# Attention of a vision layer as one stream of slots, with queries and keys spread by DMA

## The chip, the core and the metric

The kernel runs on one core of a Trainium2 chip. The metric is the device time of one launch in microseconds (us). TensorE is called PE, VectorE DVE, ScalarE ACT, GpSimd POOL and SyncE SP. SP issues nearly all DMAs.

## The reference

Four batches of 512 tokens pass through a gated token layer, get one class token in front (513 rows of 256), then differential attention and a mixture of experts, each with a residual:

```python
h = concat(cls_tok, relu(x @ W0.T) * (x @ W1.T) @ Wo.T)           # [4, 513, 256]
n = layernorm(h)                                                  # 16 heads of size 16
a1, a2 = causal_softmax(n@Wq1, n@Wk1), causal_softmax(n@Wq2, n@Wk2)
h = h + normalise_heads((a1 - lam * a2) @ (n @ Wv)) @ Wc
h = h + experts(layernorm(h))   # 64 experts, 8 of them for each token, and a shared one
```

## The kernel before

Two blocks follow each other. The second (router, pages of rows for the experts, expert loop, sum) is untouched. The first holds the token layer and the attention, and is what changes.

A batch has 16 heads. A head's 512 rows are cut into four row tiles, and one row tile of one head is a **slot**: 64 slots a batch, s = 4 n + i. In a slot PE makes the two causal score tiles of row tile i (`scores`: i + 1 column tiles each, f32r, with a bf16 matmul that adds the mask, L996 and L998). DVE takes the row maximum (L765), ACT the exponential with its sums (L521, tile `pr`). Later DVE combines the two softmaxes (`coefs` L687 and L689, then L776), PE transposes the result (`turn`, L1008), DVE or ACT copies the transposes out (`att_t`, L760 or L507), and PE multiplies them with the values (`values`, L1023, i + 1 products of 32 columns). When a head's four tiles stand in the one PSUM bank `YB`, DVE scales them into `yraw` (`take_y`, L697), and only then may the next head's first product overwrite the bank: `values` waits for `y_sb`.

Each queue runs its slots in a fixed order. The lags are constants: in slot s the combination of slot s - 4 (`L_ATT`), the transposes of s - 5 (`L_TURN`), the products of s - 7 (`L_PV`). A function `schedule` puts the work of other stages, in **pieces**, into half slots: `x`, `gu`, `to`, `xh`, `qk`, `qkt` (token layer, layer norm, query and key projections of the next batch), `v` (values of this batch), `yt`, `pc` (output projection of the batch before), `tt`, `tv`, `ty` (the class of row 513, whose softmax is called the tail). A piece is some PE matmuls, then an eviction by ACT or DVE, or by ACT and then DVE.

The scores take a head's queries and keys spread over the 128 partitions (`q4`, `k4`, the f32 value split into a high and a low f32r part). Before, a **repartition** piece `rp` does this on PE: two 512-column matmuls with a selection matrix for the queries, two for the keys (L916), then two ACT copies (L474) and a DVE copy (L643). It runs twice a head, ahead of the head that needs it.

At a batch's end the pipeline runs empty for seven slots while `tail_scores` makes the tail's scores; then the next batch starts. Batches 1 and 2 share one hardware loop.

The expert block needs 192 empty pages of 128 rows in DRAM; SP writes them in the prologue as eight DMAs from one SBUF tile (L331).

Of the kernel before, what the change touches and what calls it, by code (L numbers as in the profile page):

```python
# [6 lines left out]
ALU = mybir.AluOpType  # L7
# [20 lines left out]
def vit_layer(nc, x, cls_tok, W0, W1, Wo, Wq1, Wq2, Wk1, Wk2, Wv, Wc, lq1, lk1, lq2, lk2,  # L28
# [41 lines left out]
    ys = nc.dram_tensor("y_rows", [YR, D], F32, kind="Internal").ap()  # L70

# [11 lines left out]
    with ExitStack() as ctx:  # L83
# [3 lines left out]
        def sem(name):  # L87
# [8 lines left out]
        sel = sb("sel", [P, 2, 2, HG, P], F32R)  # L96
# [10 lines left out]
        lam_in = sb("lam_in", [P, 4, H, HS])  # L107
# [32 lines left out]
        rc = sb("rc", [P, 2, 2, NQ])  # L140
# [14 lines left out]
        lt = sb("lt", [TC, 1])  # L155
# [14 lines left out]
            qk_ps hi_sb lo_sb qkt_ps qkt_hi qkt_lo qblk_sb v_ps v_sb rp_ps rpq_sb rpk_sb  # L170
            ts_ps tmax_sb texp_sb tcopy_sb tstep tatt_sb tt_ps tt_sb tv_ps tm_sb ty_ps ty_sb
# [4 lines left out]
         qk_ps, hi_sb, lo_sb, qkt_ps, qkt_hi, qkt_lo, qblk_sb, v_ps, v_sb, rp_ps, rpq_sb, rpk_sb,  # L176
         ts_ps, tmax_sb, texp_sb, tcopy_sb, tstep, tatt_sb, tt_ps, tt_sb, tv_ps, tm_sb, ty_ps, ty_sb,
# [5 lines left out]
        TP = 4  # L183
        YB = 6
        BG = 7
# [4 lines left out]
        L_ATT, L_TURN, L_PV = NQ, NQ + 1, NQ + 3  # L190
        last_slot = SLOTS - 1 + L_PV

        TAIL_SLOT = SLOTS + NQ - 1

        PACE = 0.9

        NORM_Y = 3
# [4 lines left out]
        w1_raw = flat[:, EC * D:2 * EC * D].rearrange("p (c d) -> p c d", c=EC)  # L202
        wo_raw = flat[:, 2 * EC * D:2 * EC * D + DC * DE].rearrange("p (c d) -> p c d", c=DC)
# [19 lines left out]
        def schedule(first, last):  # L223


            at = [[] for _ in range(2 * (last_slot + 1))]
            for n in range(1, H):
                at[2 * (NQ * n - 3) + 1].append(("rp", 2 * n, 0))
                at[2 * (NQ * n - 2)].append(("rp", 2 * n + 1, 0))
            free = [2 * sl + half for sl in range(TAIL_SLOT) for half in range(2)  # L230
                    if (sl % NQ, half) in ((0, 0), (0, 1), (1, 0), (2, 1)) and (sl < SLOTS or half == 1)]

# [11 lines left out]
            for kind, i, t, share, first_half in todo:  # L244
                if kind == "xh":

                    first_half = stats_from + 2 * NQ
# [4 lines left out]
                if kind == "to":  # L252
                    stats_from = k
# [816 lines left out]

    NTI = PAGES
# [774 lines left out]
```

## Time and profile before

| | us |
|---|---|
| median of 3 runs | 1537.26 (1532.58 to 1547.69) |
| profiled execution, its time | 1542.45 |
| its span | 1540.5 |
| PE, DVE, ACT, POOL busy | 1209.7, 921.9, 760.2, 422.8 |
| first score matmul | 86.84 |
| second batch's first score matmul | 299.68 |
| last head taken to `yraw` | 925.07 |
| input of the expert block landed | 960.9 |

A busy time is the part of the stretch in which the engine ran at least one instruction. The clock is the one granted to TensorE, as a share of 2.4 GHz: at 0.5 it runs at 1.2 GHz, and values between are means over stretches at either level. The attention stage is the stretch from 86.8 to 930 us.

### The profile page before, as it was taken

To read this page: it belongs to the slowest core of one execution; us is meant where nothing else is said; L and a number is where in the kernel's file an instruction comes from. 1 tells how busy PE (TensorE), PEld (TensorE's weight loads), DVE (VectorE), ACT (ScalarE), POOL (GpSimd) and SP (SyncE) were. 2 spreads that over 40 slices of the span, in tenths; PEclk is the share of its full clock that TensorE was granted. 3 is DMA by queue.
4 is the path that set the end of the run, shared out by engine and by line. 5 is a ranking of instruction groups with operands and counts; after the bars stand their busy time and mean duration, and the time that the engine had idled before them with its cause. 6 is when DMAs were issued, how large, how long until landed. Compare 5 with 4: busy or idle time off the path is not lost. (4 is left out here: it accounts for less than half of the span.)

```text
span 1540.5 us, 23811 instructions
## 1 busy us (share of the span) xinstructions
PE 1209.7 (79%) x6408; PEld 923.9 (60%) x6408; DVE 921.9 (60%) x2560; ACT 760.2 (49%) x2127; POOL 422.8 (27%) x436
## 2 busy tenths in 40 slices
PE   6889989899999899988898994754153499978771
PEld 5556776666776677776666773533132387766661
DVE  4347775665767566767559772888801144456667
ACT  2156554465545474546456651243131377766671
POOL 0000110101111101111102111177775276655551
PEclk9889978898969898969899766587676799999996
DMA  9893000002000000000000003822224755666555
GB/s 219 272 351 128 22 8 1 1 1 69 11 5 1 2 15 1 15 1 1 1 14 1 1 1 104 267 98 109 106 109 137 235 166 177 181 219 188 188 164 195
DMA packets 121336, 145.78 MB, mean 95 GB/s; under 512 B 28922, under 2 KB 108417, under 8 KB 119182
## 3 DMA queue, kind: packets, MB, share of 16 engines
q1 hardware_dynamic: 103306, 107.74, 23.1%
q0 software_dynamic: 15616, 34.72, 6.2%
q10 hardware_dynamic: 2312, 2.10, 0.4%
q8 instruction: 45, 0.74, 0.2%
q14 instruction: 57, 0.47, 0.1%
HBM read 76.78 MB, written 76.07 MB: 99 GB/s over the span
## 5 line engine op out<-in xcount | busy, mean ns | idle before, releaser
L521 ACT ACTIVATE pr<-ps,negm 128x128 f32<-128x128 f32 (+3 forms) x512 | 265.7, 525 | 197.2 <-DVE negm L765 195.8
L765 DVE TENSOR_REDUCE negm<-ps 128x2 f32<-128x256 f32 (+3 forms) x256 | 209.5, 820 | 103.9 <-PE ps L998 103.6
L1317 POOL DMA_INDIRECT y_rows<-x2t x192 | 190.2, 991 | 142.1 <-ACT x2t L1391 74.1
L390 POOL TENSOR_TENSOR ysq<-y 128x512 f32<-128x512 f32 (+1 forms) x20 | 20.8, 1038 | 757.6 <-DVE y L715 757.6
L1023 PEld LDWEIGHTS ps<-v,att_t 128*128 128x128 f32 x1280 | 198.5, 220 | 47.1 <-issue 34.6
L1023 PE MATMUL ps<-v,att_t 128*128 128x32 f32 x1280 | 198.2, 290 | 19.2 <-DVE yraw L697 15.3
L996 PE MATMUL ps<-k,q 128*128 128x128 f32 (+3 forms) x512 | 194.8, 440 | 12.8 <-ACT q L474 4.9
L1310 POOL DMA_INDIRECT x_pages<-wres,slot x136 | 131.5, 967 | 66.2 <-issue 36.5
L1382 ACT COPY hsh<-wres 128x512 f32 x192 | 118.8, 619 | 62.6 <-issue 60.0
L1008 PE MATMUL ps<-ident,pr 128*128 128x128 f32 x640 | 133.5, 311 | 17.1 <-DVE pr L776 17.1
L1798 PE MATMUL ps<-hsh,hid 128*128 128x256 f32 x384 | 129.9, 421 | 16.4 <-DVE hid L1644 12.6
L776 DVE SCALAR_TENSOR_TENSOR pr<-pr,coef 128x128 f32<-128x128 f32 (+3 forms) x256 | 139.3, 545 | 2.3
L1785 PE MATMUL ps<-ident,x2t 128*128 128x128 f32 x384 | 81.9, 297 | 69.7 <-DMA x2t<-x_pages 69.5
L996 PEld LDWEIGHTS ps<-k,q 128*128 128x128 f32 x512 | 112.1, 221 | 38.2 <-issue 20.2
L1639 DVE COPY x2t<-ps 128x256 f32<-128x256 f32 x192 | 80.8, 421 | 81.9 <-PE ps L1785 78.6
L1785 PEld LDWEIGHTS ps<-ident,x2t 128*128 128x128 f32 x384 | 72.3, 199 | 94.5 <-issue 55.0
L998 PE MATMUL ps<-causal,identb 128*128 128x128 bf16 x512 | 123.8, 247 | 0.0
L1792 PE MATMUL ps<-x2t,hsh 128*128 128x128 f32 x768 | 123.0, 285 | 0.1
L1644 DVE TENSOR_TENSOR hid<-x2t 128x128 f32<-128x128 f32 x192 | 56.2, 293 | 106.5 <-ACT x2t L1387 98.5
L1008 PEld LDWEIGHTS ps<-ident,pr 128*128 128x128 f32 x640 | 96.5, 185 | 21.6 <-DVE pr L776 21.1
L1792 PEld LDWEIGHTS ps<-x2t,hsh 128*128 128x128 f32 x768 | 107.8, 203 | 0.6 <-DVE x2t L1639 0.5
L521 ACT ACTIVATION_READ_ACCUMULATOR pr<-ps,negm 128x1 f32 x512 | 101.5, 198 | 0.0
(267 smaller groups left out, 2069.6 us busy)
## 6 DMA issues: line engine op xcount, KB each, us to landing
x_pages<-empty_row SPq DMA_DIRECT2D x8, 3264.0 KB, 25.4
x2t<-x_pages SPq DMA_DIRECT2D x192, 128.5 KB
xraw<-in_x_dram SPq DMA_DIRECT2D x4, 2048.0 KB, 9.2
wres<-in_L_ffn_up_w_dram SPq DMA_DIRECT2D x8, 1024.0 KB, 11.9
wres<-in_L_ffn_down_w_dram SPq DMA_DIRECT2D x8, 1024.0 KB, 12.2
wsh<-y_rows SPq DMA_DIRECT2D x6, 1024.0 KB, 5.3
work<-y_rows SPq DMA_DIRECT2D x6, 1024.0 KB
wres<-y_rows SPq DMA_DIRECT2D x4, 1024.0 KB, 9.0
```

The source lines that it names most:

```text
L521: e = nc.scalar.activation(pr[:, n % 2, m, po[i]:po[i] + nk], score_view(i)[:, m, :], ACT.Exp, bias=negm[:, n % 2, i, m:m + 1], accum_out= ...
L765: nc.vector.tensor_reduce(negm[:, n % 2, i, :], score_view(i), AX_X, ALU.max, negate=True).then_inc(max_sb, 1)
L776: nc.vector.scalar_tensor_tensor(out=pr[:, n % 2, 0, cut], in0=pr[:, n % 2, 1, cut], scalar=coef[:, n % 2, i:i + 1], in1=pr[:, n % 2, 0, cut],
L996: nc.tensor.matmul(dst[:, m, :], q4[:, n % 2, m, P * i:P * (i + 1)], k4[:, n % 2, 0:nk], start=True, stop=False)
L998: last = nc.tensor.matmul(dst[:, m, P * i:nk], identb[:, :], causal[:, :], start=False, stop=True)
L1008: last = nc.tensor.transpose(ps[:, TP + c % 2, P * j:P * (j + 1)], pr[:, n % 2, 0, po[i] + P * j:po[i] + P * (j + 1)], ident[:, :])
L1023: last = nc.tensor.matmul(ps[:, YB, VD * i:VD * (i + 1)], att_t[:, po[i] + P * j:po[i] + P * (j + 1)], v[:, j, VD * n:VD * (n + 1)], start ...
L1310: nc.gpsimd.indirect_dma_start(xs[:, :], bass.IndirectOffsetOnAxis(slot[0:m, t, j:j + 1].bitcast(U32), 0), xc[0:m, k, j, :], None).then_in ...
L1317: nc.gpsimd.indirect_dma_start(ys[:, :], bass.IndirectOffsetOnAxis(xg[:, u, IDW:IDW + 1].bitcast(U32), 0), y[:, i % WB, :], None, bounds_c ...
L1785: last = nc.tensor.transpose(ps[:, u % 2, P * c:P * (c + 1)], xg[:, u, c:D:DC], ident[:, :])
L1792: last = nc.tensor.matmul(ps[:, 2 + u % 2, 0:P], wst[:, u % WB, I * c:I * (c + 1)], xgt[:, u % 2, c, :], start=(c == 0), stop=(c == DC - 1))
L1798: nc.tensor.matmul(ps[:, 4 + u % 2, 0:D], hid[:, u % 2, :], wst[:, u % WB, DC * I:WC], start=True, stop=True).then_inc(down_ps, 1)
```

## The change

Everything happens in the first block. There are 256 slots in one stream over all four batches, unrolled, with no draining between them; values are kept for two batches. The order inside a slot is the same on PE for all: scores, transposes, products, then at most one piece. On DVE: maximum, combination, transposes out, `take_y`, piece. The lags grow to 5, 7 and 9 slots; `take_y` runs 10 slots behind the scores (`L_Y`). The tail's scores become pieces (`so`, `ts`) in slots 8, 10 and 11 of the batch they belong to. The prologue computes batch 0's values in place of its tail.

The repartition leaves PE, ACT and DVE. After each `qk` piece SP writes the split queries or keys to a DRAM scratch in the head's order (`split_store`, four DMAs of 256 KB), and two heads ahead of its use a head's tiles are read back into one of three buffers (`head_load`, three DMAs, 512 KB together). The empty pages are written as 48 DMAs of 557 KB, one per head.

```diff
+    head_dram = nc.dram_tensor("head_scratch", [2, 2, NG, HG, 2, 4, HS, S], F32, kind="Internal").ap()
...
-        q4 = sb("q4", [P, 2, 2, S], F32R)
-        k4 = sb("k4", [P, 2, S], F32R)
-        v = sb("v", [P, NR, H * VD])
+        QB = 3
+        q4 = sb("q4", [P, QB, 2, S], F32R)
+        k4 = sb("k4", [P, QB, S], F32R)
+        v = sb("v", [P, 2, NR, H * VD])
...
+        PIECE_BANK = (1, 3, BG, BG)
+        FILLS = 48
-        L_ATT, L_TURN, L_PV = NQ, NQ + 1, NQ + 3
-        last_slot = SLOTS - 1 + L_PV
+        L_ATT, L_TURN, L_TAKE, L_PV, L_Y = NQ + 1, NQ + 3, NQ + 4, NQ + 5, NQ + 6
+        END = B * SLOTS + L_Y + NQ
...
+            early = [("x", c, 1) for c in range(DC)] + [("gu", k, 1) for k in range(GU)]
+            middle = [(kind, i, -1) for kind, i in projection_pieces] + [("to", i, 1) for i in range(NR)]
+            late = ([("xh", i, 1) for i in range(NR)] + [("qk", j, 1) for j in range(2)] + [("v", i, 1) for i in range(NR)]
+                    + [("qk", j, 1) for j in range(2, 2 * NG)] + [("qkt", 0, 1)])
+            tail = {2 * NQ: ("so", 0, 0), 2 * NQ + 2: ("ts", 0, 0), 2 * NQ + 3: ("ts", 1, 0)}
...
+            def split_store(b, j):
+                g, qk = divmod(j, 2)
+                sp.wait_ge(lo_sb, b * (2 * NG) + (j + 1))
...
+                for c in range(4):
+                    part = c // 2 if qk == 0 else c % 2
+                    sp.dma_start(head_dram[b % 2, qk, g, :, :, c, :, :].rearrange("j m d n -> (j m) d n"),
+                                 (qs, ks)[qk][:, part, g, 0:S].bitcast(F32)).then_inc(split_out[min(g, 1)], 16)
+            def head_load(n):
+                b, g, j = n // H, n % H // HG, n % HG
+                sp.wait_ge(split_out[min(g, 1)], 128 * (b + 1) if g == 0 else 64 * splits[1])
+                wait(sp, s_ps, NQ * (n - QB + 1))
+                for m in range(2):
+                    sp.dma_start(q4[4 * HS * m:4 * HS * (m + 1), n % QB, m, :].bitcast(F32),
+                                 head_dram[b % 2, 0, g, j, m].rearrange("c d n -> (c d) n")
+                                 ).then_inc(head_in[n % QB], 16)
+                sp.dma_start(k4[:, n % QB, :].bitcast(F32),
+                             head_dram[b % 2, 1, g, j].rearrange("m c d n -> (m c d) n")).then_inc(head_in[n % QB], 16)
...
-            for k in range(0, PAGES, PAGES // 8):
...
+            for sl in range(B * SLOTS):
+                if sl % NQ == 2 and sl // NQ < FILLS:
...
+                n = sl // NQ + QB - 1
+                if sl % NQ == 0 and QB <= n < B * H:
+                    head_load(n)
...
+                elif kind == "qk":
+                    split_store(t, i)
...
-            def batch(b, first, last):
...
-                    if s >= L_PV + NQ - 1 and (s - L_PV) % NQ == NQ - 1:
-                        take_y(b, (s - L_PV) // NQ)
...
+            for sl in range(END):
+                if sl < B * SLOTS:
+                    n, i = divmod(sl, NQ)
+                    dve.wait_ge(s_ps, sl + 1)
+                    nc.vector.tensor_reduce(negm[:, n % 2, i, :], score_view(i), AX_X, ALU.max, negate=True
+                                            ).then_inc(max_sb, 1)
+                c = sl - L_ATT
+                if 0 <= c < B * SLOTS:
+                    n, i = divmod(c, NQ)
+                    if i == 0:
+                        coefs(n)
...
+                c = sl - L_Y
+                if 0 <= c < B * SLOTS and c % NQ == NQ - 1:
+                    take_y(c // NQ)
+                if sl in piece_at:
+                    piece(*piece_at[sl], PIECE_BANK[sl % NQ])
...
+                if i == 0:
+                    pe.wait_ge(head_in[n % QB], 48 * (n // QB + 1))
...
+            def values(c):
+                (b, n), i = divmod(c // NQ, H), c % NQ
+                pe.wait_ge(attt_even if c % 2 == 0 else attt_odd, c // 2 + 1)
...
                 if i == 0:
-                    wait(pe, y_sb, b * H + n)
+                    wait(pe, y_sb, c // NQ)
...
+            for sl in range(END):
+                if sl < B * SLOTS:
+                    scores(sl)
+                if 0 <= sl - L_TURN < B * SLOTS:
+                    turn(sl - L_TURN)
+                if 0 <= sl - L_PV < B * SLOTS:
+                    values(sl - L_PV)
+                if sl in piece_at:
+                    run(*piece_at[sl], PIECE_BANK[sl % NQ])
```

The table from `hosted` puts these pieces into the slots with i = 0 of a batch, in order: x, gu, so, gu, yt, yt, pc, to, to, ty, none, none, none, qk, qk, qkt. Slots 43 to 59 hold the eight `qk` and the five `v` pieces.

The order on the queues changes at three places. First PE, at the product that waits for `take_y`. `ident,pr` are transposes, `v,att_t` products, `k,q` scores. Before, in the first batch:

```order
L1023 MATMUL ps<-v,att_t 128x32 [waits attt_odd]
L1023 MATMUL ps<-v,att_t 128x32 x3
L1008 MATMUL ps<-ident,pr 128x128 [waits attt_odd,att_sb]
L1008 MATMUL ps<-ident,pr 128x128
L851 MATMUL ps<-ident,xraw 128x128 [waits x_in,rpk_sb]
L851 MATMUL ps<-ident,xraw 128x128 x3
L996 MATMUL ps<-k,q 128x512 [waits rpq_sb,exp_sb]
L998 MATMUL ps<-causal,identb 128x128
L996 MATMUL ps<-k,q 128x512
L998 MATMUL ps<-causal,identb 128x128
L1023 MATMUL ps<-v,att_t 128x32 [waits y_sb,attt_even]
```

In the change, in the first batch:

```order
L948 MATMUL ps<-k,q 128x256 [waits exp_sb]
L950 MATMUL ps<-causal,identb 128x128
L948 MATMUL ps<-k,q 128x256
L950 MATMUL ps<-causal,identb 128x128
L960 MATMUL ps<-ident,pr 128x128 [waits attt_even,att_sb]
L960 MATMUL ps<-ident,pr 128x128 x2
L975 MATMUL ps<-v,att_t 128x32 [waits y_sb,attt_even]
```

The product that waits for `y_sb` stood behind the scores of row tile 3; it now stands behind the scores and transposes of a slot with row tile 1, and no repartition matmuls stand there.

Second DVE, at `take_y` (`yraw`), before:

```order
L765 TENSOR_REDUCE negm<-ps 128x2 [waits s_ps]
L643 CAST k<-ps 128x512 [waits s_ps,rp_ps]
L776 SCALAR_TENSOR_TENSOR pr<-pr,coef 128x384
L599 TENSOR_TENSOR hid_tok<-gate,ps 128x256 [waits to_ps,gate_sb]
L697 TENSOR_TENSOR yraw<-ps,rc 128x128 [waits pv_ps]
```

And in the change:

```order
L608 SCALAR_TENSOR_TENSOR ks<-ps,ks 128x512 [waits hi_sb]
L751 TENSOR_REDUCE negm<-ps 128x2 [waits s_ps]
L679 RECIPROCAL rc<-lsum 128x8 [waits y_sb,exp_sb]
L681 SCALAR_TENSOR_TENSOR coef<-lsum,neg_lam,rc 128x4 [waits coef_sb]
L760 SCALAR_TENSOR_TENSOR pr<-pr,coef 128x128 [waits coef_sb]
L689 TENSOR_TENSOR yraw<-ps,rc 128x128 [waits pv_ps]
```

`take_y` stood at the end of its slot, with the next slot's maximum (L765) behind it. It now stands behind the maximum of its own slot (L751), which waits for that slot's scores, and behind the coefficients and a combination.

Third SP in the change, in the prologue ahead of the first scores:

```order
L309 DMA h_scratch<-h 128x256 x4
L309 DMA h_scratch<-h 1x256
L321 DMA head_scratch<-qs 8x16x512 x4
L321 DMA head_scratch<-ks 8x16x512 x4
L329 DMA q<-head_scratch 64x512 x2
L332 DMA k<-head_scratch 128x512
```

The stores of the first group of heads, then the loads of three heads, stand where the empty pages stood.

## Rows read from the trace of the kernel before

**Rows 1.** Windows of the span: busy us and instructions by engine, TensorE clock, DMA share, GB/s
```profile
0.00:86.80 86.80, 65.64 (x250) 47.63 (x250) 31.32 (x116) 17.42 (x44) 5.09 (x21) 0.92 0.91 257
86.80:299.70 212.90, 193.00 (x1064) 144.84 (x1064) 143.86 (x322) 116.12 (x356) 17.18 (x10) 0.89 0.24 76
299.70:523.00 223.30, 205.00 (x1126) 154.24 (x1126) 147.26 (x329) 119.12 (x364) 21.19 (x12) 0.89 0.05 15
523.00:746.30 223.30, 204.80 (x1115) 153.24 (x1116) 144.82 (x322) 118.04 (x362) 21.12 (x12) 0.89 0.02 6
746.30:930.00 183.70, 162.43 (x911) 124.41 (x910) 133.38 (x285) 108.24 (x336) 21.57 (x12) 0.83 0.01 4
930.00:1540.50 610.50, 378.86 (x1946) 299.50 (x1946) 321.24 (x1186) 281.27 (x666) 336.62 (x370) 0.81 0.52 167
```

**Rows 2.** Waits of PE in 86.8 to 930 us: us in total, times, longest
```profile
PE ps L1008 <- DVE pr L776: 17.1, 36, 1.2
PE ps L1023 <- DVE yraw L697: 15.3, 29, 1.1
PE ps L996 <- ACT q L474: 4.9, 7, 1.1
PE ps L905 <- DVE k L643: 4.5, 4, 1.1
PE ps L916 <- ACT q L474: 3.7, 3, 1.2
```

**Rows 3.** Timeline of PE, full clock, then half clock: start, duration, instruction
```profile
206.19 0.70 PE L916 MATMUL ps<-qs,sel 128*128 128x512 f32 x2
...
206.73 0.34 PE L996 MATMUL ps<-k,q 128*128 128x384 f32 x1
...
218.46 1.20 PE L916 MATMUL ps<-qs,sel 128*128 128x512 f32 x2
...
219.46 0.52 PE L996 MATMUL ps<-k,q 128*128 128x384 f32 x1
```

**Rows 4.** Timeline of DVE and PE around one head's first slots
```profile
360.73 0.20 DVE L687 RECIPROCAL rc<-lsum 128x8 f32<-128x8 f32 x1
...
360.96 0.22 DVE L689 SCALAR_TENSOR_TENSOR coef<-lsum,neg_lam,rc 128x4 f32<-128x4 f32 x1
...
361.22 0.35 DVE L776 SCALAR_TENSOR_TENSOR pr<-pr,coef 128x128 f32<-128x128 f32 x1
...
361.22 0.23 PE L998 MATMUL ps<-causal,identb 128*128 128x128 bf16 x1
...
361.49 0.69 DVE L765 TENSOR_REDUCE negm<-ps 128x2 f32<-128x512 f32 x1
...
368.65 0.29 DVE L697 TENSOR_TENSOR yraw<-ps,rc 128x128 f32<-128x128 f32 x1 [0.33 <-PE ps L1023]
```

**Rows 5.** Timeline of PE, three transposes and what follows them
```profile
210.64 0.53 PE L1008 MATMUL ps<-ident,pr 128*128 128x128 f32 x3
210.92 0.31 PE L996 MATMUL ps<-k,q 128*128 128x128 f32 x1
```

**Rows 6.** Timeline of one projection piece's two evictions
```profile
64.60 0.60 ACT L450 ACTIVATE qs<-ps 128x512 fp32r<-128x512 f32 x1 [3.38 <-PE ps L890]
...
65.23 0.69 DVE L620 SCALAR_TENSOR_TENSOR qs<-ps,qs 128x512 fp32r<-128x512 f32 x1 [2.38 <-ACT qs L450]
```

**Rows 7.** Timeline and windows: two idle gaps of PE, and the clock after them
```profile
213.51 0.66 PE L881 MATMUL ps<-ident,xh 128*128 128x128 f32 x2 [2.02 <-DVE xh L663]
...
220.00:230.00 10.00, 9.28 (x43) 8.08 (x43) 6.14 (x12) 5.11 (x17) 0.00 (x0) 0.50 0.00 0
...
1450.00:1460.00 10.00, 7.12 (x44) 6.03 (x45) 6.06 (x17) 6.21 (x16) 5.11 (x7) 1.00 0.72 227
...
1455.61 0.51 PE L1785 MATMUL ps<-ident,x2t 128*128 128x128 f32 x2 [1.61 <-DMA x2t<-x_pages]
```

**Rows 8.** DMA issues: count, KB each, us to landing
```profile
xraw<-in_x_dram SPq DMA_DIRECT2D x4, 2048.0 KB, 9.2
```

More of the change, by code:

```diff
@@ new lines, in vit_layer @@
+        plan = hosted()
+        slot_of = {piece: sl for sl, piece in plan.items()}
+        piece_at = {}
+        for b in range(B):
+            for sl, (kind, i, dt) in plan.items():
+                if 0 <= b + dt < B:
+                    piece_at[SLOTS * b + sl] = (kind, i, b + dt)
+        norm_at = {SLOTS * b + slot_of[("xh", i, 1)] - 1: (b + 1, i) for b in range(B - 1) for i in range(NR)}
+        stats_done = slot_of[("to", NR - 1, 1)]
+        prologue = ([(k, i, 0) for k, i in token_pieces()] + [("qk", j, 0) for j in range(2 * NG)]
+                    + [("v", i, 0) for i in range(NR)])
@@ L346, in _ @@
+            for i in range(NR):
+                store(B - 1, i, pc_sb, o, o_dram, o_out)
             sp.wait_ge(h_out, 16 * NR * B)
             sp.wait_ge(o_out, 16 * NR * B)
-            sp.wait_ge(pages_out, 16 * 8)
+            sp.wait_ge(pages_out, 16 * FILLS)
         @block.gpsimd
@@ L1019, in values, with run @@
                 if i == 0:
-                    wait(pe, y_sb, b * H + n)
+                    wait(pe, y_sb, c // NQ)
                 for j in range(i + 1):
                     last = nc.tensor.matmul(ps[:, YB, VD * i:VD * (i + 1)], att_t[:, po[i] + P * j:po[i] + P * (j + 1)],
-                                            v[:, j, VD * n:VD * (n + 1)], start=(j == 0), stop=(j == i))
+                                            v[:, b % 2, j, VD * n:VD * (n + 1)], start=(j == 0), stop=(j == i))
                 last.then_inc(pv_ps, 1)
-            def run(kind, i, b, dt, bank):
-                bank_free(b, bank)
-                before[bank] = (kind, i, dt)
-                piece(kind, i, b + dt, bank)
-            def batch(b, first, last):
-                at = schedule(first, last)
-                for s in range(last_slot + 1):
-                    if s < SLOTS:
-                        scores(b, s)
-                    if s == TAIL_SLOT and not last:
-                        tail_scores(b + 1)
-                    for kind, i, dt in at[2 * s]:
-                        run(kind, i, b, dt, bank_of(2 * s))
-                    if s >= L_PV:
-                        values(b, s - L_PV)
-                    if s >= L_TURN and s - L_TURN < SLOTS:
-                        turn(b, s - L_TURN)
-                    for kind, i, dt in at[2 * s + 1]:
-                        run(kind, i, b, dt, bank_of(2 * s + 1))
+            def run(kind, i, t, bank):
+                if (kind, i) != ("ts", 1):
+                    bank_free(bank)
+                before[bank] = (kind, i, t)
+                piece(kind, i, t, bank)
             for k, (kind, i, t) in enumerate(prologue):
@@ L1059, in _ @@
                 pe.wait_ge(s2, v2)
-            tail_scores(0)
-            batch(0, True, False)
-            kind, i, dt = last_piece
-            with pe.Fori(1, B - 1) as b:
-                before[BG] = (kind, i, dt - 1)
-                batch(b, False, False)
-            before[BG] = (kind, i, dt - 1)
-            batch(B - 1, False, True)
+            for sl in range(END):
+                if sl < B * SLOTS:
+                    scores(sl)
[3 more added lines that the diff above has]
+                    values(sl - L_PV)
+                if sl in piece_at:
+                    run(*piece_at[sl], PIECE_BANK[sl % NQ])
             for k, (kind, i) in enumerate(projection_pieces):
-                run(kind, i, B - 1, 0, k % 4)
+                run(kind, i, B - 1, k % 4)
     NTI = PAGES
```

478 lines of the change are left out of this document (194 added, 284 removed).

## The prediction

> **What bounds the kernel now.** I read the windows by batch first [rows 1]. The attention stage, 86.8 to 930 us, is 843.2 us of the 1540.5 us span, and PE is busy in 193.00 + 205.00 + 204.80 + 162.43 = 765.2 us of it, 91%, against at most 147 of 223 us for DVE and 119 for ACT. So PE is the bound there, with 78 us idle. Its clock is 0.89 in three batches and 0.83 in the last: at levels of 1.0 and 0.5 that is about 22% of the time at 1.2 GHz. The waits of PE come next [rows 2]: the largest are for the combined softmax (17.1 us) and for `yraw` (15.3 us), and three lines wait 13.1 us together for the copies of the repartition. Then I looked at single instructions in the timeline for what the change removes and adds. The prologue and the 610.5 us after the attention [rows 1] run code that changes little or not at all.
>
> **Removed: the repartition matmuls.** From the start of a pair of L916 matmuls to the start of the next instruction it is 206.73 - 206.19 = 0.54 us at the full clock and 219.46 - 218.46 = 1.00 us at half [rows 3]. With 22% of the time at half, a pair costs 0.78 x 0.54 + 0.22 x 1.00 = 0.64 us, and 64 heads have 128 pairs, two of them ahead of the stage: 126 x 0.64 = **81 us of PE**. PE is the bound, so it is on the path. The copies on ACT and DVE go too; they lie beside PE's work and count only as waits.
>
> **Removed: waits.** The 4.9 + 4.5 + 3.7 us for repartition copies have nothing left to wait for. The transposes now run two slots behind the combination's own slot where they ran one behind, so the 17.1 us should go. The old 15.3 us wait for `yraw` is replaced by the new one below. Together **45.5 us**; the other 32 us of PE's idle time stay.
>
> **Added: a wait behind `take_y`.** A head's first product waits for `yraw` of the head before, as ever. But both now fall into the slot with row tile 1: `take_y` runs ten slots behind the scores of a head's last tile and the next head's first product nine behind its own. On DVE `take_y` stands behind the maximum of that very slot, which needs the scores that PE has just made. From the last mask matmul's start the maximum starts after 361.49 - 361.22 = 0.27 us and takes 0.69; reciprocal and coefficients take 0.23 and 0.26 from start to start; the combination 0.35; `take_y` 0.29 [rows 4]. Sum 2.09 us. PE in that time has the mask matmul, 0.23 us, and three transposes, 0.28 us to the next start [rows 5]: 0.51. It stands idle for **1.58 us, once a head**: 64 x 1.58 = 101 us. Behind the product waiting on PE are the slot's piece and the next slot's scores, so nothing fills the gap.
>
> It can be longer. Where the slot before (row tile 0) has a piece that DVE evicts, DVE comes late to the maximum. A query or key piece takes 0.60 us on ACT and then until 65.92 us on DVE, 1.3 us after its first eviction began [rows 6]; the scores of the next slot hide about 0.5 of that, so up to 0.8 more. By the table 9 of 16 slots with i = 0 have such a piece (gu twice, so, to twice, ty, qk twice, qkt), most of them lighter. I take 0.55 us for 9 x 4 heads, +20 us. The bounds of the new wait: 64 x 1.2 = 77 us (at half clock PE's own work in that time is longer) and 64 x 2.4 = 154 us (a late DVE each time). I take **121 us**, nearer the computed floor.
>
> **Added: a lower clock.** Two gaps show both outcomes [rows 7]. After 2.02 us idle at 213.5 us, in a stretch of transposes and short products, the clock is 0.50 and stays there through 220 to 230 us although PE is busy in 9.28 of 10 us. In the expert loop, where long matmuls fill the rest, 1.61 us idle leave the clock at 1.00 [rows 7]. The change takes 512-column matmuls out of each head and puts a gap of 1.6 us or more into each. The busy work that is left, 765.2 - 81 = 684 us at a mean clock of 0.88, becomes 708 us at 0.85, which I take: **+24 us**. Bounds: 0.91 gives 661 us, -23; 0.78 gives 772, +88.
>
> The Trainium skill, "TensorE: Matmul & The Clock Gate", section "A second HAM failure mode: psum-queue depth-cycling", says that short idle times of PE between groups of matmuls, when a PSUM bank is cycled, make the clock swing between its levels. By that rule the clock term would lie at its upper bound; the second gap of rows 7 speaks against it, the first for it.
>
> **Transfers.** A head's load is issued two heads, 8 slots, ahead, some 26 us at the present pace of 843.2/256 = 3.3 us a slot. An input load of 2048 KB lands in 9.2 us [rows 8], and a head's 512 KB need at most that. In slots 43 to 59 eight times 1 MB are stored, beside some 2 MB of head loads and 2 MB of empty pages: 12 MB at 2 MB in 9.2 us are 55 us, and the 17 slots last 56. That holds, without much to spare, and the rate includes a landing time that queued transfers share. I cost it at 0. SP also has each head's load ahead of the slot's own stores, so no late piece holds it back by more than a slot.
>
> **Prologue and ends.** Ahead of the first scores the tail's scores and two repartitions go; five value pieces and two serial DMA trips come, with the trips beside six projection and five value pieces. A trip costs under 9.2 us by rows 8. Between -6 and +8 us; I take 0. The batch boundaries save the little idle time that PE has there, the last drain is two slots longer: 0.
>
> **Sum.** -81 - 45.5 + 121 + 24 = +18.5 us. Against the profiled execution's own time, 1542.45 us, that is 1561. The median of the runs is 1537.26, 5.2 lower, so I predict **1556 us**: a little slower. A run of this kernel cannot tell a change under 1%, 15 us, from none.
>
> **Rivals.**
>
> *PE's work decides and the wait stays short (faster).* PE is 91% busy and loses 81 us of work and 45.5 us of waits, which is sure. If DVE is mostly on time, the new wait is near 101 us less what half clock hides, some 90, and with the clock at 0.90 (669 us, -15): -81 - 45.5 + 90 - 15 = -51, 1486 us. For it: DVE is busy in under 147 of 223 us and loses the key copies, and every slot now has a dense piece to keep the clock. Against: the first gap of rows 7, and nine DVE pieces ahead of the gap. It decides if the clock term and the late DVE together stay under 25 us. Chance 0.33.
>
> *The clock falls at most gaps.* Clock 0.80 in the stage: 684 x 0.88/0.80 = 752 us, +68. With the other terms -5.5: +62, 1600 us. For it: the slots with layer norm and tail pieces (some 10 of 64) and the last batch's second half, which has no pieces, are as thin as the stretch around 213 us. By the rule of the Trainium skill named above the time would come out here. Chance 0.18.
>
> *Loads come late.* If the burst of stores delays the first loads of each next batch by ten us or more beyond their 26 us lead, at three batches and for two or three heads each, that is 30 to 60 us on top: about 1600 us. The profile has no DRAM round trip of this kind. Chance 0.07.
>
> *My forecast,* with its own range of 1535 to 1580: chance 0.42, of which a third is within 1%.
>
> So faster by over 1% 0.31 (the first rival, nearly whole), within 1% 0.21, slower 0.48. The range takes the first rival down to 1480 (wait 90, clock 0.91) and the clock's bound of 0.78 with the wait as summed: 1556 - 24 + 88 = 1620, and a little for late loads: **1480 to 1630**.
>
> **What would show it.** In the profile after: PE's wait for `yraw` at the product line, 64 times (before 29 times) with a mean of 1.9 us, 121 us in sum; if it is under 60 us, the main step is wrong. Waits for the combination nearly gone. PE busy in the stage about 708 us and idle about 150. The clock of the stage near 0.85. Scores waiting for `head_in` (a DMA as releaser) in none or few heads. First scores at 80 to 95 us. The stage after the attention 610 us long within 3 us. A stage under 800 us, or PE waiting for DMA by tens of us, would make the prediction wrong.

## The result, and the profile after

| | us |
|---|---|
| changed kernel, median of 4 runs | 1621.59 (1617.04 to 1624.79) |
| kernel before, median of 4 runs | 1536.56 (1532.58 to 1547.69) |
| ratio after/before, 95% interval | 1.0545 (1.0501 to 1.059) |
| profiled execution, its time and span | 1624.79, 1623.2 |

Some executions run in a slower state at a lower clock; of all runs in this document one did, 1490.46 us of the kernel with `take_y` one slot earlier, which is in that kernel's median and not in its ratio.

The change costs 85 us, where 19 to 20 were forecast. The windows of the changed kernel answer to [rows 1]. Columns: start and end, length, then busy us and instructions of PE, PEld, DVE, ACT, POOL, then TensorE's granted clock, DMA share, GB/s.

```profile
0.00:87.90 87.90, 67.87 (x234) 45.47 (x234) 26.28 (x81) 18.35 (x45) 5.09 (x21) 0.84 0.53 140
87.90:320.00 232.10, 188.92 (x907) 138.41 (x907) 125.16 (x285) 92.69 (x310) 17.11 (x10) 0.74 0.43 136
320.00:550.00 230.00, 201.27 (x1045) 150.04 (x1046) 133.17 (x295) 100.40 (x329) 21.04 (x12) 0.81 0.39 123
550.00:780.00 230.00, 198.02 (x1023) 147.31 (x1023) 133.03 (x308) 98.93 (x326) 18.13 (x11) 0.80 0.36 112
780.00:1015.00 235.00, 202.41 (x1000) 167.32 (x999) 141.84 (x319) 97.53 (x333) 24.33 (x13) 0.62 0.18 55
87.90:1015.00 927.10, 790.62 (x3972) 603.08 (x3972) 533.20 (x1204) 389.55 (x1296) 80.61 (x46) 0.74 0.34 106
1015.00:1623.20 608.20, 376.41 (x1946) 296.59 (x1946) 321.43 (x1186) 281.58 (x666) 336.58 (x370) 0.81 0.52 167
```

The stretches before and after the attention stage are as long as they were (87.9 for 86.8 us, 608.2 for 610.5). The stage itself grew from 843.2 to 927.1 us. PE was busy in 765.2 us of it [rows 1] and is now busy in 790.6, although 240 of its 4212 matmul records of the stage are gone; it is idle in 136.5 us where it was in 78. The clock fell from about 0.88 to 0.74, and to 0.62 in the last quarter. So less work takes longer, because TensorE runs at 1.2 GHz more of the time: in 480 of 927.1 us, where it was 208 of 843.2.

The waits of PE in 87 to 1015 us (total us, times, longest) answer to [rows 2]:

```profile
PE ps L975 <- DVE yraw L689: 107.3, 61, 3.6
PE ps L948 <- DMA k<-head_scratch: 14.0, 1, 14.0
PE ps L960 <- DVE att_t L769: 3.6, 8, 1.0
PE ps L948 <- ACT pr L528: 2.8, 3, 1.3
```

The wait for `yraw`, 29 times 15.3 us in all before, is now met 61 times. One such wait in the timeline (start, duration, instruction, in brackets the idle time before it and what ended it), with the DVE work that PE waited for:

```profile
403.06 0.23 PE L950 MATMUL ps<-causal,identb 128*128 128x128 bf16 x1
...
403.12 0.50 PE L960 MATMUL ps<-ident,pr 128*128 128x128 f32 x3
403.33 0.69 DVE L751 TENSOR_REDUCE negm<-ps 128x2 f32<-128x512 f32 x1 [0.66 <-PE ps L950]
...
403.94 0.19 DVE L679 RECIPROCAL rc<-lsum 128x8 f32<-128x8 f32 x1
...
404.16 0.22 DVE L681 SCALAR_TENSOR_TENSOR coef<-lsum,neg_lam,rc 128x4 f32<-128x4 f32 x1
404.42 0.35 DVE L760 SCALAR_TENSOR_TENSOR pr<-pr,coef 128x128 f32<-128x128 f32 x1
...
404.69 0.28 DVE L689 TENSOR_TENSOR yraw<-ps,rc 128x128 f32<-128x128 f32 x1
...
405.12 0.60 PE L975 MATMUL ps<-v,att_t 128*128 128x32 f32 x2 [1.49 <-DVE yraw L689]
```

This is the chain of the prediction, link by link: maximum, reciprocal, coefficients, combination, then `yraw`; 1.49 us idle, where 1.58 were worked out. And the clock in the 4 us from a product that had waited, for four of the waits (3.32, 1.50, 1.49 and 1.19 us long), same columns as the windows above:

```profile
378.81:382.81 4.00, 4.00 (x11) 3.25 (x11) 0.00 (x0) 0.00 (x0) 0.00 (x0) 0.50 0.02 4
393.51:397.51 4.00, 4.00 (x27) 3.46 (x27) 1.23 (x2) 0.88 (x4) 0.00 (x0) 1.00 0.11 33
405.12:409.12 4.00, 4.00 (x13) 3.24 (x13) 0.00 (x0) 0.18 (x1) 0.00 (x0) 0.59 0.08 29
475.27:479.27 4.00, 4.00 (x20) 3.52 (x20) 3.49 (x8) 1.24 (x4) 1.04 (x1) 0.50 0.01 2
```

Read so for all 61, the clock is under 0.9 after 52 and at 1.00 after 9. That alone says little, for 28 of the 52 waits began at half clock already, as the fourth row's did, and 61% of all stretches of 4 us in this stage are under 0.9. The telling count is that of the 33 waits that began at the full clock: after 24 of them it fell within 4 us, after 9 it did not. In the kernel before all 29 waits for `yraw`, 0.53 us long on average, began at the full clock, and it fell after one.

### The profile page after: what moved, and what is told of

Its sections match the earlier page's. It is cut to its first block and busy times, and to the rows that moved or that the text cites. A ratio compares the mean times of both kernels' runs of the same rounds, so it can differ in the third digit from the quotient of the medians.

```text
span 1623.2 us, 22549 instructions
## 1 busy us (share of the span) xinstructions
PE 1234.9 (76%) x6152; PEld 945.1 (58%) x6152; DVE 880.9 (54%) x2471; ACT 689.5 (42%) x2007; POOL 422.3 (26%) x436
## 5 line engine op out<-in xcount | busy, mean ns | idle before, releaser
L751 DVE TENSOR_REDUCE negm<-ps 128x2 f32<-128x256 f32 (+3 forms) x256 | 209.9, 820 | 199.2 <-PE ps L950 198.5
L975 PE MATMUL ps<-v,att_t 128*128 128x32 f32 x1280 | 223.3, 314 | 107.3 <-DVE yraw L689 107.3
L975 PEld LDWEIGHTS ps<-v,att_t 128*128 128x128 f32 x1280 | 223.7, 252 | 125.0 <-issue 125.0
L948 PE MATMUL ps<-k,q 128*128 128x128 f32 (+3 forms) x512 | 241.3, 528 | 19.4 <-DMA k<-head_scratch 14.0
L948 PEld LDWEIGHTS ps<-k,q 128*128 128x128 f32 x512 | 132.5, 260 | 48.7 <-issue 34.2
L960 PE MATMUL ps<-ident,pr 128*128 128x128 f32 x640 | 152.2, 350 | 3.7 <-DVE att_t L769 3.6
L950 PE MATMUL ps<-causal,identb 128*128 128x128 bf16 x512 | 137.9, 273 | 0.0
L1717 PE MATMUL ps<-ident,x2t 128*128 128x128 f32 x384 | 82.1, 297 | 67.9 <-DMA x2t<-x_pages 67.6
L950 PEld LDWEIGHTS ps<-causal,identb 128*128 128x128 bf16 x512 | 60.1, 117 | 74.9 <-issue 57.9
```

Source lines behind the costliest of these rows:

```text
L751: nc.vector.tensor_reduce(negm[:, n % 2, i, :], score_view(i), AX_X, ALU.max, negate=True).then_inc(max_sb, 1)
L948: nc.tensor.matmul(dst[:, m, :], q4[:, n % QB, m, P * i:P * (i + 1)], k4[:, n % QB, 0:nk], start=True, stop=False)
L950: last = nc.tensor.matmul(dst[:, m, P * i:nk], identb[:, :], causal[:, :], start=False, stop=True)
L960: last = nc.tensor.transpose(ps[:, TP[c % 2], P * j:P * (j + 1)], pr[:, n % 2, 0, po[i] + P * j:po[i] + P * (j + 1)], ident[:, :])
L975: last = nc.tensor.matmul(ps[:, YB, VD * i:VD * (i + 1)], att_t[:, po[i] + P * j:po[i] + P * (j + 1)], v[:, b % 2, j, VD * n:VD * (n + 1)] ...
L1717: last = nc.tensor.transpose(ps[:, u % 2, P * c:P * (c + 1)], xg[:, u, c:D:DC], ident[:, :])
```

## The experiments

Theory A: each wait for `yraw` costs its own time and pulls the clock down behind it. Theory B: the clock fell because the 512-column matmuls of the repartition are gone, whatever the gaps. Theory C: the new transfers slow the work or come late. Ratios are to the kernel before, with 95% intervals.

**The wait taken away: `take_y` ahead of the maximum.** In DVE's slot:

```diff
+                c = sl - L_Y
+                if 0 <= c < B * SLOTS and c % NQ == NQ - 1:
+                    take_y(c // NQ)
                 if sl < B * SLOTS:
                     ...maximum, combination, copy...
-                c = sl - L_Y
-                if 0 <= c < B * SLOTS and c % NQ == NQ - 1:
-                    take_y(c // NQ)
```

> The changed kernel, with take_y of DVE moved ahead of the slot's maximum, nothing else. In the changed kernel PE waits 107 us for yraw in the attention stage, and the stage runs at a granted clock of 0.74 with 790 us busy. Theory A (the wait at each head costs its own time and also pulls the clock down): the wait goes (under 15 us) and the clock returns to 0.85 or more, busy about 700 us; 1622 - 100 - 80 = about 1440 us. Theory B (the clock fell because the 512-column repartition matmuls are gone, whatever the gaps): the wait goes, busy stays near 790 us, clock near 0.75; about 1520 us. Theory C (transfers slow the work): wait and clock hardly change the DMA part; 1520 us and a wait on head loads.

1494.78 us, ratio 0.9702 (0.9628 to 0.9776). The stage in its windows, and two of PE's waits:

```profile
85.70:889.50 803.80, 723.01 (x3972) 559.75 (x3972) 531.20 (x1204) 389.47 (x1296) 81.35 (x46) 0.81 0.39 123
```
```profile
PE ps L975 <- DVE yraw L689: 27.3, 27, 2.1
PE ps L960 <- DVE att_t L772: 17.7, 19, 2.3
```

The stage is 123 us shorter than in the changed kernel: 55.7 less idle, and 67.6 less busy time for the same 3972 records. The clock gives more than the wait itself. One move of three lines turns 5% slower into 3% faster. But a quarter of the wait is left, and the clock is 0.81, under theory A's 0.85 and under the 0.88 of the kernel before: the time lies between A's 1440 and B's 1520.

**The wait added alone, to the kernel before.** All repartition matmuls stay:

```diff
                         (combination)
+                    if s >= L_PV + NQ and (s - L_PV) % NQ == 0:
+                        take_y(b, (s - L_PV) // NQ - 1)
...
-                    if s >= L_PV + NQ - 1 and (s - L_PV) % NQ == NQ - 1:
-                        take_y(b, (s - L_PV) // NQ)
+                    if s == last_slot:
+                        take_y(b, H - 1)
```

> The kernel before, with take_y moved to where the changed kernel has it: one slot later, behind that slot's maximum and combination, in the slot in which PE makes the next head's first product. All repartition matmuls stay. PE should stand about 1.3 to 1.6 us idle once a head, 85 to 100 us in sum where it waited 15. Theory A (the gaps pull the clock down): the stage clock falls from 0.88 to about 0.78, some 80 us more of busy time; 1537 + 80 + 80 = about 1700 us. Theory B (the lost 512-column matmuls pull it down): the clock stays at 0.87 or more and only the wait is added; about 1610 us.

1708.11 us, ratio 1.1096 (1.1026 to 1.1166). The stage, and the wait:

```profile
86.80:1098.00 1011.20, 842.85 (x4212) 641.70 (x4212) 577.00 (x1258) 466.18 (x1417) 80.61 (x46) 0.80 0.07 21
```
```profile
PE ps L1025 <- DVE yraw L697: 139.2, 56, 3.4
```

The same 4212 records take 843 us where they took 765, and the clock goes from 0.88 to 0.80, with every 512-column matmul in place. Of the 56 waits 45 began at the full clock, and after 35 of these the next 4 us are under 0.9. The wait alone costs 90 us of idle time and 78 us of clock. It is longer here than in the changed kernel, 2.5 us on average against 1.76, so the 78 us are not the share of the gaps there. But a gap is enough to pull the clock down, without lost matmuls (B) and without heads going through DRAM (C); with the run before this one, neither B nor C can be the whole cause.

**The wait kept, but filled.** Seven dummy matmuls of 512 columns, whose results are overwritten (`fill` is the identity, read four times over), right before it; in this and the later diffs the reshaping of the bank is left out:

```diff
                 if i == 0:
+                    for _ in range(7 if c + L_PV < B * SLOTS else 0):
+                        nc.tensor.matmul(ps[:, 3, :], identb[:, :], fill, start=True, stop=True)
                     wait(pe, y_sb, c // NQ)
```

> The changed kernel, with seven dummy matmuls of 512 columns on PE right ahead of the wait for yraw, once a head, 1.5 us of work at the full clock; the wait itself and its length stay. The result of the dummies is overwritten. Theory A (idle gaps pull the clock down): the clock rises to 0.88 or more; the useful busy time falls by about 100 us while the dummies cost little since they fill the wait; about 1530 us. Theory B (density of the slots outside the gap): part of the clock comes back, as the dummies are 512-column matmuls as well, less than A; 1560 to 1600 us. If neither is right (transfers, something else): 1620 us or a little more, clock 0.75.

1519.17 us, ratio 0.9872 (0.9802 to 0.9943), where theory A said 1530 and B 1560 to 1600. The wait was expected to stay; most of it is gone.

```profile
85.40:911.00 825.60, 744.68 (x4406) 532.47 (x4406) 530.15 (x1204) 388.48 (x1296) 81.47 (x46) 0.92 0.38 120
```
```profile
PE ps L977 <- DVE yraw L690: 16.8, 24, 1.7
```

There are 434 dummies more, and the kernel is 102 us faster than the changed one. All the dummies (min, median, max in ns), and seven in a row in the timeline:

```profile
L974 PE MATMUL ps<-identb x434: 379/379/634, 106.3 to 887.1; 128*128 128x512 bf16 x145
...
106.33 1.67 PE L974 MATMUL ps<-identb 128*128 128x512 bf16 x7
```

From start to start they take (1.67 - 0.38)/6 = 0.215 us at the full clock, and about twice that in the fifth of them that ran at half; summed over the trace the 434 take about 115 us. The useful work is then 745 - 115 = 630 us, 160 less than in the changed kernel, and PE is idle in 80.9 us, 56 less. DVE's order and the chain behind `yraw` are as in the changed kernel. It is not a clean test of idleness alone, though: the dummies are dense work too, more of it (434 matmuls of 512 columns) than the repartition's 252. The next run puts dense work elsewhere.

**The gaps kept, the slots made denser.** One dummy in each slot, ahead of the piece.

```diff
+                if sl < B * SLOTS and piece_at.get(sl, (0, 0))[0:2] != ("ts", 1):
+                    bank_free(PIECE_BANK[sl % NQ])
+                    nc.tensor.matmul(ps[:, PIECE_BANK[sl % NQ], :], identb[:, :], fill, start=True, stop=True)
```

> The changed kernel, with one dummy matmul of 512 columns on PE in each of the 256 slots, ahead of the slot's piece, 0.22 us at the full clock, 0.43 at half; the gap at each head stays as it is. This puts back more long matmuls than the change took out (256 of 512 columns). Theory A (the gaps pull the clock down): the clock stays near 0.75 and the dummies cost 256 x 0.28 = 72 us; about 1690 us. Theory B (density): the clock returns to 0.85 or more, useful busy time falls by about 100 us, the dummies cost 60; about 1580 us.

1600.73 us, ratio 1.0426 (1.0339 to 1.0512).

```profile
87.70:983.70 896.00, 746.23 (x4224) 551.46 (x4224) 531.71 (x1204) 391.94 (x1296) 80.74 (x46) 0.85 0.35 110
```
```profile
PE ps L976 <- DVE yraw L690: 115.9, 62, 3.4
```

Theory A said 1690 and an unchanged clock, B 1580 and 0.85. The wait for `yraw` is whole (115.9 us), yet the clock rises from 0.74 to 0.85 and the kernel is 21 us faster with 252 matmuls more. So density counts too: A alone does not do.

How the two share the loss can be read from the stretches that TensorE spent at half clock. Over the attention stage of each trace:

| kernel | stretches | us at half clock in all | us each |
|---|---|---|---|
| before | 20 | 208 | 10 |
| before, wait added | 39 | 414 | 11 |
| changed | 37 | 480 | 13 |
| changed, `take_y` first | 21 | 306 | 15 |
| changed, wait filled | 23 | 127 | 6 |
| changed, one dummy in each slot | 40 | 261 | 7 |

The number of falls goes with the gaps: about 20 without the long waits, about 40 with them, and dummies outside the gaps leave it at 40. The time until the clock comes back goes with the density: one dummy in each slot halves it, and in the changed kernel, without the repartition's matmuls, it is 2 to 4 us longer than in the one before. So the loss of dense work seems to have a part as well, as theory B says: with most of the gaps gone, the clock is still 0.81. That share is argued, since the two kernels differ in more than these matmuls.

**Real work in the gap.** In the slots where a head's first product waits, PE's piece goes ahead of it.

```diff
+                if sl in piece_at and (sl - L_PV) % NQ == 0:
+                    run(*piece_at[sl], PIECE_BANK[sl % NQ])
                 ...values...
-                if sl in piece_at:
+                if sl in piece_at and (sl - L_PV) % NQ != 0:
                     run(*piece_at[sl], PIECE_BANK[sl % NQ])
```

> The changed kernel, with PE's own piece put ahead of the first product in the slots in which that product waits for yraw (elsewhere the order is kept). DVE's order is untouched. So real work, not dummies, stands in the gap, in those of the 64 slots that have a piece. Theory A (idle gaps cost their own time and pull the clock down): the wait shrinks by the pieces' 0.5 to 1.5 us to some 50 us, and the clock rises towards the 0.85 to 0.9 that the dummies brought; about 1540 us. Rival (only the size of the wait counts): -50 us, clock 0.75, about 1570. Rival (DVE's eviction of that piece stands behind the yraw copy, nothing else moves): 1620, if the piece only shifts the wait.

1552.94 us, ratio 1.0097 (1.006 to 1.0134). The wait for `yraw` is 72.9 us in 49 places, the stage's clock 0.78, PE busy in 749.2 of 851.6 us. That is near theory A's 1540, but short of it in the clock (0.85 to 0.9 expected) and in the wait (some 50 us expected). It was at half clock for 382 us in 25 stretches: fewer than with all the gaps, and no shorter on average (15 us). The last batch has no piece in most of these slots, so its gaps stay.

**`take_y` one slot earlier.** `L_Y = NQ + 5` for `NQ + 6`, and with it centring and projection. In this kernel the tail row's centring is overwritten by a neighbouring group's before it is scaled, so that row comes out different; the instructions and their number are the same.

> The changed kernel with the constant L_Y one lower (9 for 10): take_y falls into the slot in which the head's last product is made, behind its combination and copy and ahead of its piece's eviction; centring and the output projection move one slot earlier with it. Theory A: as with take_y ahead of the maximum, but DVE no longer reaches it behind an evicted piece, so the remaining wait for yraw (27 us there) should be under 15 us: 1475 to 1495 us. Rival: take_y now waits on DVE for the head's last product, and the piece and the next maximum stand behind it; then waits for the maximum or the combination appear on PE and the time is 1510 or more.

1472.72 us, ratio 0.9611 (0.9529 to 0.9694).

```profile
86.30:856.00 769.70, 695.58 (x3972) 543.05 (x3972) 532.88 (x1204) 389.73 (x1296) 80.43 (x46) 0.84 0.41 128
```
```profile
PE ps L960 <- DVE att_t L769: 30.9, 28, 2.2
```

The wait for `yraw` is off PE's list. The wait for the copied transposes is 30.9 us where it was 17.7, less than the rival feared; what makes it longer was not tested. The stage is 34 us shorter than with `take_y` ahead of the maximum; 27 of them are busy time at the higher clock.

**The head load of 14 us.** With `take_y` ahead of the maximum, the repartition's stores are counted by two groups of heads, (0, 1) and (2, 3), not by group 0 and all others.

```diff
-  ... .then_inc(split_out[min(g, 1)], 16)
+  ... .then_inc(split_out[g // 2], 16)
-                sp.wait_ge(split_out[min(g, 1)], 128 * (b + 1) if g == 0 else 64 * splits[1])
+                sp.wait_ge(split_out[g // 2], 64 * splits[g // 2])
```

> take_y ahead of the maximum, and the stores of the repartition are counted by two groups of heads (0 and 1, 2 and 3) where they were counted as group 0 and all others. The load of head 4 then no longer waits for the stores of groups 2 and 3 of the prologue. In the kernel with take_y first alone, PE waited 15.4 us for that one load. If that wait is exposed as the trace says, 1495 - 14 = about 1480 us, and the wait for head loads in the attention stage is under 6 us. Rival: the transfers are only pushed together and another load is late by as much: 1495 us.

1492.68 us, ratio 0.9691 (0.9627 to 0.9755), as without it, where 1480 was expected; PE still waits for the load:

```profile
PE ps L948 <- DMA k<-head_scratch: 13.7, 1, 13.7
```

My reading of that wait was wrong. The timeline of SP's queue in this run shows what holds the loads of heads 3 and 4: SP itself. A group of four stores occupies it for 4 to 5.5 us, and six such groups are issued ahead of the next head's load:

```profile
94.75 5.45 SPq L321 DMA_DIRECT2D head_scratch<-qs  x4
...
110.46 4.76 SPq L321 DMA_DIRECT2D head_scratch<-ks  x4
115.27 1.30 SPq L349 DMA_DIRECT2D x_pages<-empty_row  x1
116.61 1.28 SPq L287 DMA_DIRECT2D xraw<-in_x_dram  x1
118.02 3.40 SPq L329 DMA_DIRECT2D q<-head_scratch  x2
```

**The last batch's thin slots, filled.** On top of that kernel, two dummies in each of the last batch's slots that have no piece. They are 48; the expectation counted 49.

```diff
+                elif (B - 1) * SLOTS <= sl < B * SLOTS:
+                    bank_free(PIECE_BANK[sl % NQ])
+                    for _ in range(2):
+                        nc.tensor.matmul(ps[:, PIECE_BANK[sl % NQ], :], identb[:, :], fill, start=True, stop=True)
```

> As the kernel with the stores counted by two groups, with two dummy matmuls of 512 columns in each of the 49 slots of the last batch that have no piece (results unused). In the kernel with take_y first the last batch ran at a granted clock of 0.65 where the other three had 0.83 to 0.88. Theory B (thin slots let the clock fall without any gap): the last batch rises to 0.85 or more, its useful work falls by about 30 us, the dummies cost 49 x 0.43 = 21 us: 10 to 20 us below the kernel beside it, and clock of the last batch 0.85. Theory A alone (only gaps count): the clock there stays at 0.65 and the kernel is 25 to 35 us slower than the one beside it.

1474.27 us, ratio 0.9574 (0.9512 to 0.9637). The last batch from its tail scores to its last product, without the dummies:

```profile
719.40:879.00 159.60, 151.80 (x798) 126.67 (x798) 113.22 (x251) 79.11 (x267) 19.67 (x10) 0.68 0.14 40
```

and with them:

```profile
715.40:859.70 144.30, 133.63 (x878) 103.53 (x878) 112.53 (x251) 78.89 (x267) 19.68 (x10) 0.89 0.16 45
```

Here PE is 95% busy in the first row and yet at 0.68. In the second it has 80 records more, is busy 18 us less, and the stretch is 15.3 us shorter. PE has nine gaps of over 0.2 us in either row (7.7 and 9.9 us), and the clock falls 4 and 5 times; but a stretch at half clock lasts 26 us on average in the first and 6 in the second. So in the last batch a few gaps pull the clock down as before, and the thin slots keep it down. That thin slots lower it with no gap at all is not shown.

**All together.** `take_y` one slot earlier (the tail row's centring moved clear), stores counted by two groups, the last batch's dummies, and in the prologue:

```diff
+                if j in (3, 5):
+                    head_load(QB + (j - 3) // 2)
```

> All that has helped so far, together: take_y one slot earlier (L_Y 9, with the tail row's centring kept clear of the neighbouring one), stores counted by two groups, two dummy matmuls in each of the last batch's slots without a piece; and new, the prologue's SP order: the loads of heads 3 and 4 are issued between the stores of groups 1 and 3, since the profile showed head 3's load issued at 118 us behind 24 stores that take 4 to 5.5 us of SP each. From the kernel with the last batch filled (1474 us): -14 us for the 14 us load wait, -15 us for the wait for yraw that goes (28 us there) less a rise of the wait for the copied transposes; about 1445 us, the load wait under 5 us. Rival: earlier loads delay the stores behind them and head 8 waits instead; 1460 us.

1432.59 us, ratio 0.9333 (0.9256 to 0.941): 189 us under the changed kernel, 105 under the one before.

```profile
85.70:820.90 735.20, 684.17 (x4068) 522.75 (x4068) 530.06 (x1204) 389.36 (x1296) 80.44 (x46) 0.88 0.42 134
```
```profile
PE ps L963 <- DVE att_t L772: 22.7, 26, 1.8
PE ps L951 <- DMA k<-head_scratch: 7.6, 4, 4.6
```

It was forecast at 1445. PE's longest wait for a load is now 4.6 us. The counting by groups alone had left it at 13.7, so it was the order on SP's queue that held that load. The waits for loads are not gone, though: the three kernels below have the same order on SP and wait 15.7 to 21.5 us in all, in three or four waits of at most 8.5, one near 142 us and the others near the starts of the later batches, behind the burst of stores.

Two more ways to place dummies were run beside it: one in every slot,

> As the combined kernel, but one dummy matmul of 512 columns in every slot of all four batches in place of two in the last batch's empty slots. 256 x 0.22 us are 56 us at the full clock. If density is what keeps the clock now that the gaps are gone, the attention stage's clock rises from about 0.88 to 0.95 or more and gives back 684 x 0.88 x (1/0.88 - 1/0.95) = 50 us: no gain, 1445 to 1460 us. Rival: the remaining half-clock time follows the remaining waits only; then the clock stays and the kernel is 40 to 55 us slower, about 1495 us.

and two in every slot without a piece, of all batches.

> As the combined kernel, but the two dummy matmuls in every slot without a piece of all four batches, not of the last alone (some 17 more slots in each of the first three batches, 51 x 0.43 = 22 us of dummies more). If the thin slots are where the clock falls in the first three batches, their clock of 0.85 to 0.88 rises by 0.04 or more, worth 25 us: within 5 us of the combined kernel. Rival: they are too few to matter, and the kernel is 15 to 22 us slower than the combined one.

1443.29 us (0.937, 0.9305 to 0.9435) and 1443.79 us (0.9359, 0.9292 to 0.9427). Both medians are 11 us above the combined kernel's, but the intervals overlap with its own, so no difference is shown. The stage's clock rose to 0.92 and 0.91, and the dummies used up what it gave, as the first expectation had it; the second had expected to end within 5 us. With most of the gaps gone, dummies were seen to pay only in the last batch, where the slots are thin.

Last, the combined kernel without any dummy:

> The combined kernel without any dummy matmul: take_y one slot earlier, stores counted by two groups, loads of heads 3 and 4 between the prologue's stores. The last batch's clock should fall back from 0.92 to about 0.75, as in the kernel with take_y one slot earlier alone. The dummies saved 15 us where take_y stood ahead of the maximum; here the wait for yraw is gone as well, so 8 to 15 us: 1440 to 1448 us. Rival: with no gap left the last batch keeps its clock without dummies, and the kernel is as fast as the combined one or a few us faster, 1425 to 1433 us.

1456.78 us, ratio 0.9481 (0.9441 to 0.9522). The first three batches keep a clock of 0.87, the last has 0.73:

```profile
PE ps L950 <- DMA k<-head_scratch: 15.7, 3, 6.1
```
```profile
85.60:687.70 602.10, 555.15 (x3176) 425.65 (x3176) 415.17 (x948) 309.66 (x1029) 59.17 (x34) 0.87 0.48 153
687.70:844.80 157.10, 142.68 (x799) 118.38 (x798) 115.08 (x256) 79.43 (x267) 21.54 (x12) 0.73 0.14 41
```

The dummies of the last batch are worth 24 us by the medians and 23 by the ratios, more than the 8 to 15 expected. Against the kernel before, 0.89 and 0.83 [rows 1], the lost 512-column matmuls seem to be missed hardly in the batches whose slots have pieces, but in the last one. No run puts them back alone, so that is argued.

## Why the prediction was wrong

The repartition matmuls (L916) of the kernel before in its attention stage, columns as in the windows, PE and PEld alone:

```profile
86.80:930.00 843.20, 103.11 (x252) 47.85 (x252) 0.88 0.08 26
```

The forecast was +18.5 us on the profiled execution and it measured +82.3 (1624.79 against 1542.45); its direction held, its size did not. By its own steps:

- **Repartition matmuls, -81, and waits, -45.5.** The trace of the changed kernel has no repartition matmul and 240 records fewer in the stage. In the kernel before they were busy for 103.11 us there (the row above), overlaps with their neighbours included. Busy time multiplied by the clock gives the work in us at the full clock (the clock here from the time at half: 0.877 before, 0.741 after). It went from 671 to 586 us, which is 97 us of PE at the old clock. So this term, with all that moved in or out of the stage beside it, was about 16 us too small. The waits for repartition copies and for the combination are off PE's list. The 32 us of other idle time came out as 29.2 (136.5 - 107.3), 14.0 of it a new wait for a load. No run took the matmuls away alone, so the 97 is an estimate.
- **The new wait, 121 us.** Measured 107.3 us, 61 times, mean 1.76. At the full clock it was 1.49 or 1.50 us where DVE came in time, against 1.58 worked out, up to 3.3 us where it came late, and 2.0 on average over 33 waits; 28 waits began at half clock, most of them 1.19 us long, three of them 3.5 or 3.6. The place and the chain held, and the size nearly, 14 us less.
- **The clock, +24 us: the step that failed.** The work of 684 us at a clock of 0.88 was put at 708 us at 0.85; it measured 790.6 at 0.74. Against the forecast 684 the term is +107, not +24; against the 668 us that the work left by the estimate above it is about +122. Either is beyond my own bound of +88. The busy time missed by 83 us; less 14 us of wait and 3 of other idle time, and about 2 for the stages around, that is the 64 us that the sum is short. I had two gaps in the rows [rows 7], one of each kind, and took a value between them but near the milder. That second gap lies in the expert loop, and it was no fair witness for the attention stage: there the clock fell after 24 of the 33 waits that met it at its full level. I also set the two causes side by side in one sentence, and priced neither: the gaps (68 us of busy time, by the kernel with `take_y` first) and the thin slots (15 to 24 us in the last batch alone, by its dummies).
- The Trainium skill, "TensorE: Matmul & The Clock Gate", section "A second HAM failure mode: psum-queue depth-cycling", has short idle times between groups of matmuls make the clock swing. The traces agree: the stage has 37 stretches at half clock with the waits and 21 with `take_y` first, and its 3972 records are busy for 790.6 and 723.0 us. By that rule the term lay at its upper bound, and I gave its rival only 0.18.
- **Transfers, 0.** Nearly so: one load came 14.0 us late, where none was to. The storing burst at each batch's end did no harm in this kernel; in the faster ones, where there is less time for it, the first loads of later batches came late by up to 7.6 us. The late one stood on SP behind the prologue's 24 stores, at 4 to 5.5 us each four; I had looked at bytes and at the waits that SP stands behind, not at the time that the stores hold SP.
- **Prologue and end, 0.** First scores at 87.9 us (80 to 95 forecast), stage after the attention 608.2 us (610 within 3). Both held.
- **The rivals.** "The clock falls at most gaps" (1600 us) was what happened, and even it stopped at a clock of 0.80 where 0.74 came. The faster rival needed a wait near 90 us and a clock of 0.90, and neither came. The kernel with `take_y` first comes near its 1486 us, but by another way: 27.3 us of wait and a clock of 0.81.

The busy times go as the clock, as the prediction had assumed, where the same work is compared: 765 x 0.88/0.80 = 842 us, measured 843 in the kernel before with the wait added; 790.6 x 0.74/0.81 = 722, measured 723.0 with `take_y` first. From the forecast 684 us the clock of 0.74 gives 813 where 790.6 was measured, since less work was left than forecast. So the conversion was sound; the clock put into it was not.

## What to carry to other kernels

Where PE is the bound and its work is made of short matmuls, price a new wait of PE at about twice its own length: here 90 us of idle time took 78 us more by the clock, and 56 us took 68. Whether a kernel with denser work between the gaps pays as much was not tested. Before a wait is accepted, look at which instruction on the other engine must come first and whether it can simply be issued first; where neither that nor real work fills the gap, dummy matmuls inside it can pay: here they took about 115 us, of which 56 had been idle, and won 102. Read the granted clock per stage and per batch, and count both how often it falls and how long it stays down: the first went with the gaps, the second with thin slots. A stretch 95% busy can spend most of its time at half clock, and dummies there can pay for themselves, but they brought nothing more where the clock was already near 0.9.

## What was not expected of the hardware

- PE at 95% busy (151.80 of 159.60 us) was granted 0.68 of the full clock; with matmuls added to it, it was 15.3 us shorter.
- Waits of 1.19 us, measured at half clock, kept recurring with the clock at 0.50 after each: in the last quarter of the changed kernel 10 of 18 waits show it, the last six in a row. At half clock PE's own work covers 0.3 us more of DVE's chain (1.49 to 1.19), too little to close the gap, so the clock stays where it is; that reading is argued from the rows, not tested.
- The price of SP as an issuer: four stores of 256 KB each to DRAM took it 4 to 5.5 us, 24 of them 30 us, and a load queued behind them came late. The DMA engines were at a share of 0.55 and 201 GB/s in these 30 us of the kernel with the stores counted by groups; whether the time goes into issuing or into a queue that has no room is not shown.
